# The gate of a fused MoE–attention–MoE block: transposes of raw rows, statistics first, tile counts by small products, slot table without GpSimd

**Profile.** One profiled execution on the slowest core, in us unless ns is written; L12 is line 12 of the kernel. 1 busy time (PEld: TensorE's weight loads), 2 busy tenths in 40 slices (PEclk: granted clock), 3 DMA queues, 4 the chain that ended last, 5 costly groups with the idle time before them and its releaser, 6 DMA issues. The chain is left out here.

```text
span 1434.0 us, 25704 instructions
## 1 busy us (share of the span) xinstructions
PE 1064.9 (74%) x9256; PEld 747.9 (52%) x9256; DVE 826.1 (58%) x1636; ACT 698.6 (49%) x1553; POOL 562.8 (39%) x716
## 2 busy tenths in 40 slices
PE   4425888888289949999999999991753278888850
PEld 1113777777288834555555555540721267776740
DVE  3586333333158628888888888850746933333327
ACT  4532443434256514777777777781364133334320
POOL 1254666665336531222232232241025356666630
PEclk9666999999669976999999999995876589999985
DMA  5330222222638552323543643612124022222229
GB/s 198 104 110 26 82 85 81 82 83 80 217 101 262 177 144 58 80 78 91 118 100 87 128 105 75 132 38 71 61 89 146 0 70 82 84 82 82 84 80 320
DMA packets 95735, 149.64 MB, mean 104 GB/s; under 512 B 15744, under 2 KB 65664, under 8 KB 95616
## 3 DMA queue, kind: packets, MB, share of 16 engines
q1 hardware_dynamic: 81792, 110.25, 27.5%
q0 software_dynamic: 13824, 37.77, 8.2%
HBM read 90.81 MB, written 56.89 MB: 103 GB/s over the span
## 5 line engine op out<-in xcount | busy, mean ns | idle before, releaser
L1418 ACT ACTIVATE h_prob<-h_psS 128x512 f32<-128x512 f32 x576 | 313.0, 598 | 94.6 <-PE h_psS L1343 78.5
L1443 DVE TENSOR_REDUCE h_part<-h_psM 128x2 f32<-128x1024 f32 (+3 forms) x256 | 258.2, 1023 | 28.8 <-PE h_psM L1322 17.9
L1478 POOL TENSOR_SCALAR_AFFINE_SELECT h_prob<-h_prob 128x256 f32<-128x256 f32 x256 | 99.4, 406 | 317.8 <-ACT h_prob L1418 317.8
L543 POOL DMA_INDIRECT ys<-m_y,m_slot_u x144 | 142.2, 987 | 148.6 <-ACT m_y L630 120.8
L565 PE MATMUL m_psG<-m_wgu,m_x_hi 128*128 x576 | 200.2, 429 | 0.3 <-issue 0.3
L1370 PE MATMUL h_psO<-h_prob,a_VP 128*17 128x256 f32 (+3 forms) x3072 | 188.1, 333 | 9.3 <-ACT h_OT L1409 8.8
L1322 PE MATMUL h_psM<-h_KT,h_QT 48*128 48x512 f32 (+3 forms) x768 | 166.9, 451 | 22.3 <-DMA h_QT<-a_QD 18.7
L565 PE MATMUL m_psY<-m_wdn,m_h_hi 128*128 x576 | 130.9, 309 | 65.7 <-DVE m_h_lo L653 57.1
L537 POOL DMA_INDIRECT m_xg<-xn,m_slot_u x144 | 139.7, 970 | 69.5 <-issue 37.2
L647 DVE TENSOR_TENSOR m_h<-m_act_g,m_psG 128x256 f32<-128x256 f32 x144 | 60.2, 418 | 179.6 <-ACT m_act_g L623 156.4
L623 ACT ACTIVATE m_act_g<-m_psG 128x256 f32<-128x256 f32 x144 | 56.3, 391 | 181.5 <-PE m_psG L565 157.8
(11 more groups left out here) (207 smaller groups left out, 1795.5 us busy)
## 6 DMA issues: line engine op xcount, KB each, us to landing
m_stage<-gate_up SPq DMA_DIRECT2D x16, 512.0 KB, 3.7
xn<-m_XN SPq DMA_DIRECT2D x16, 512.0 KB, 5.3
p_yg<-ys SPq DMA_DIRECT2D x16, 512.0 KB, 5.8
a_KD<-p_parts SPq DMA_DIRECT2D x32, 256.0 KB, 2.9
a_QD<-p_parts SPq DMA_DIRECT2D x32, 256.0 KB, 3.0
h_KT<-a_KD SPq DMA_DIRECT2D x64, 128.0 KB
h_QT<-a_QD SPq DMA_DIRECT2D x64, 128.0 KB
a_OD<-h_OT SPq DMA_DIRECT2D x128, 64.0 KB, 2.2
```

The costliest lines, as they stand in the source:

```text
L543: pool.indirect_dma_start(ys_d[:, :], bass.IndirectOffsetOnAxis(ap=slot_u[:, b, 1:2], axis=0), y[b % R][:, :], None).then_inc(stored[b % R ...
L1418: act.activation(prob[k % NP][:, h, :], psS[x % NS][:, :], ACT.Exp).then_inc(s_read, 1)
L1443: m = dve.tensor_reduce(out, psM[k % NM][:, :, at:at + n], AX.X, ALU.max, negate=True)
L1478: m = pool.affine_select(block, block, [[0, 2], [1, P]], ALU.is_ge, 0.0, 0, -1)
```

**Starting point.**

| what | us |
|---|---|
| median of 3 runs | 1433.89 (1433.03 to 1435.23) |
| the profiled execution, its own time | 1435.97 |
| its span in the trace | 1434.0 |
| busy: PE, DVE, ACT, POOL | 1064.9, 826.1, 698.6, 562.8 |
| first gate: DVE's first work, last work, experts' first gather | 3.65, 128.05, 129.31 |
| second gate: DVE's first work, last work | 1030.11, 1148.81 |
| first gate, ACT, copies psL to lgT (8) | 4.6 busy |
| first gate, ACT, square roots (8) | 2.3 busy |
| first gate, PE, transposes of XN (64) and scores (32) | 12.9 and 18.9 busy |

**Computes.**

```python
def _layernorm(x, axis=-1, eps=1e-05):
    m = jnp.mean(x, axis=axis, keepdims=True)
    v = jnp.var(x, axis=axis, keepdims=True)
    return (x - m) / jnp.sqrt(v + eps)
...
    logits = x @ gate_weight.T
    probs = jax.nn.softmax(logits.astype(jnp.float32), axis=-1)
    top_w, top_i = jax.lax.top_k(probs, K)
    if NORM_TOPK:
        top_w = top_w / jnp.clip(jnp.sum(top_w, -1, keepdims=True), 1e-12)
    primary_mask = jnp.zeros((E,), bool).at[top_i[:, :S].reshape(-1)].set(True)
    sim = jnp.where(primary_mask[None, :], similarity_matrix.astype(jnp.float32), -jnp.inf)
    best_j = jnp.argmax(sim, axis=-1)
    best_sim = jnp.max(sim, axis=-1)
    expert_map = jnp.where(~primary_mask & (best_sim >= THRESHOLD), best_j, ids)
    rerouted = expert_map[top_i]
...
x = x + 0.5 * _L0_ffn_ref(_layernorm(x, axis=-1), ...)
x = x + _L0_attn_ref(_layernorm(x, axis=-1), ...)
x = x + 0.5 * _L0_ffn_ref(_layernorm(x, axis=-1), ...)
```

**Patch.**

- PE transposes the rows of X themselves, not XN. The gate's weights have the mean over the channels taken off (`middle`), so that a row's mean drops out of the score; the factor 1/std is positive and alters no choice, and the gap between the two best is multiplied by it later.
- DVE measures and inverts all half groups first, with only choices(0) in between; the other choices, places and low one-hots follow. ACT's list puts the transposes' copy ahead of the root, and normal(h - 1) behind across(h - 1).
- The running counts over the tiles of a group (six adds and copies, one carry) go; eight small bf16 products on PE, with a carry of one reduction and one add per group, take their place.
- The tile number is put into the low one-hots (64 `tensor_scalar` of 128x128 in place of 8 `tensor_tensor` of 128x1024), so the product of POOL with the tile number goes. The position sum is then divided by the tile number, which costs two more operations on the slot table.
- The weights' split is cut in 24 pieces in place of 16. In the first gate the loads of x come ahead of all weights.

```diff
...
         std, rstd, shift = (sb(n, [P, NT]) for n in ("std", "rstd", "shift"))
-        oh = sb("oh", [P, NT, 2, E])
-        count, cum = sb("count", [P, NT, E]), sb("cum", [P, NT + 1, E])
-        eq, cand, rest, run1, run2 = (sb(n, [P, G, E]) for n in ("eq", "cand", "rest", "run1", "run2"))
+        middle = sb("middle", [P, CC, E])
+        oh = sb("oh", [P, NT, 2, E], BF16)
+        count, carry = sb("count", [P, NT, E], BF16), sb("carry", [P, NQ + 1, G, E], BF16)
+        eq, cand, rest = (sb(n, [P, G, E]) for n in ("eq", "cand", "rest"))
         least, top = sb("least", [P, G]), [sb(f"top{k}", [P, NT]) for k in range(2)]
-        firsts, some = sb("firsts", [P, E]), sb("some", [P, E])
+        some, firsts = sb("some", [P, E]), sb("firsts", [P, E])
         mine = sb("mine", [P, G, 2, E])
         rank = sb("rank", [P, NT, 2])
         rank_i, lo_i, hi_i = (sb(n, [P, NT, 2], I32) for n in ("rank_i", "lo_i", "hi_i"))
         lo, hi = sb("lo", [P, NT, 2]), sb("hi", [P, NT, 2])
...
-        ON_DVE = (CH - 2, CH - 1)
+        ones_b, upper_b, iota_fb = (consts[k] for k in ("ones_b", "upper_b", "iota_fb"))
         def parts(e):
-            return ((stage[e % 2][:, 0:ng], [w[:, e * ng:(e + 1) * ng] for w in wgu]),
-                    (stage[e % 2][:, ng:], [w[:, e * nd:(e + 1) * nd] for w in wdn]))
+            half = ng // 2
+            for i in range(2):
+                at = slice(i * half, (i + 1) * half)
+                yield stage[e % 2][:, at], [w[:, e * ng + i * half:e * ng + (i + 1) * half] for w in wgu]
+            yield stage[e % 2][:, ng:], [w[:, e * nd:(e + 1) * nd] for w in wdn]
+
+        def piece(h):
+
+            return h if h < 2 else h // 2 + 1
...
-                if x_d is not None:
-                    load(0)
-                    load(1)
                 sp.dma_start(gate_w[:, :, :], gate_d.rearrange("(c p) e -> p c e", p=P)).then_inc(gate_in, 16)
                 if x_d is not None:
-                    load(2)
+                    for j in range(5):
+                        load(j)
                 weights(0)
                 sp.dma_start(sim[:, :, :], sim_d.unsqueeze(0).to_broadcast([P, E, E])).then_inc(sim_in, 16)
-                if x_d is not None:
-                    load(3)
                 weights(1)
-                if x_d is not None:
-                    load(4)
                 for h in range(NH):
                     store(h)
...
             @block.tensor
             def _(pe):
                 def turn(h):
-                    pe.wait_ge(xn_done, W * (h + 1))
+                    if x_d is not None:
+                        pe.wait_ge(x_in[piece(h)], 16)
                     for c in range(CC):
                         if h >= 1:
                             pe.wait_ge(xt_done, CC * (h - 1) + c + 1)
                         for t in range(W):
-                            m = pe.transpose(psT[c][:, t * P:(t + 1) * P], XN[h % RX][:, t, c * P:(c + 1) * P], ident[:, :])
+                            m = pe.transpose(psT[c][:, t * P:(t + 1) * P], X[:, W * h + t, c * P:(c + 1) * P], ident[:, :])
                         m.then_inc(turned, 1)
...
                     for c in range(CC):
-                        m = pe.matmul(psL[0:E, :], gate_w[:, c, :], xT[h % 2][:, c, :], start=c == 0, stop=c == CC - 1)
+                        m = pe.matmul(psL[0:E, :], middle[:, c, :], xT[h % 2][:, c, :], start=c == 0, stop=c == CC - 1)
                     m.then_inc(scored, 1)
...
@@ -209,22 +209,29 @@
                     pe.wait_ge(counted, q + 1)
                     if q >= 2:
                         pe.wait_ge(placed, q - 1)
-                    out = psR[q % 2][:, 0:G * E]
-                    pe.matmul(out, consts["upper"][:, :], count[:, G * q:G * q + G, :].rearrange("p t e -> p (t e)"),
-                              start=True, stop=False)
-                    m = pe.matmul(out, consts["ones"][:, :], cum[:, G * q:G * q + G, :].rearrange("p t e -> p (t e)"),
-                                  start=False, stop=True)
+                    out = psR[q % 2]
+                    flat = lambda a: a.rearrange("p t e -> p (t e)")
+                    pe.matmul(out[:, 0:G * E], upper_b[:, :], flat(count[:, G * q:G * q + G, :]), start=True, stop=False)
+                    for j in range(1, G):
+                        pe.matmul(out[:, j * E:G * E], ones_b[:, :], flat(count[:, G * q:G * q + G - j, :]),
+                                  start=False, stop=False)
+                    m = pe.matmul(out[:, 0:G * E], ones_b[:, :], flat(carry[:, q, :, :]), start=False, stop=True)
                     if q == NQ - 1:
-                        at = G * E
-                        pe.matmul(psR[q % 2][:, at:at + E], consts["ones"][:, :], cum[:, NT, :], start=True, stop=True)
-                        m = pe.matmul(psR[q % 2][:, at + E:at + 2 * E], consts["ones"][:, :], firsts[:, :],
-                                      start=True, stop=True)
+                        pe.matmul(out[:, G * E:2 * G * E], ones_b[:, :], flat(carry[:, NQ, :, :]), start=True, stop=True)
+                        for i in range(NQ):
+                            m = pe.matmul(out[:, 2 * G * E:3 * G * E], ones_b[:, :], oh[:, G * i:G * i + G, 0, :],
+                                          start=i == 0, stop=i == NQ - 1)
                     m.then_inc(ranked, 1)
                 pe.wait_ge(gate_in, 16)
+                for c in range(CC):
+                    m = pe.matmul(psR[0][:, 0:E], consts["ones"][:, :], gate_w[:, c, :], start=c == 0, stop=c == CC - 1)
+                m.then_inc(summed, 1)
                 for h in range(NH + 2):
                     if h < NH:
                         turn(h)
+                    if h == 1:
+                        pe.wait_ge(centred, 1)
                     if 1 <= h <= NH:
                         score(h - 1)
...
                 for i in range(CH):
                     pe.wait_ge(p_made, i + 1)
-                    if i in ON_DVE:
-                        pe.wait_ge(t_dve, ON_DVE.index(i) + 1)
-                    else:
-                        pe.wait_ge(t_pool, i + 1)
-                    pe.wait_ge(lo_made, 2 * ((8 * i) // (2 * G)) + 2)
+                    pe.wait_ge(lo_made, (8 * i) // (2 * G) + 1)
                     for a in range(8):
...
                     for src, (h, _) in parts(e):
                         act.activation(h, src, ACT.Copy).then_inc(whi_done, 1)
-                deviate(0)
-                normal(0)
-                for h in range(NH + 1):
-                    if h + 1 < NH:
-                        deviate(h + 1)
+                for h in range(NH + 2):
                     if h < NH:
                         evacuate(h)
-                    if h + 1 < NH:
-                        normal(h + 1)
-                    if h >= 1:
+                        deviate(h)
+                    if 1 <= h <= NH:
                         across(h - 1)
-                    if 2 <= h:
+                        normal(h - 1)
+                    if h >= 2:
                         high(h - 2)
-                high(E - 1)
                 act.wait_ge(gap_done, 1)
                 act.activation(odds[:, :], gap[:, :], ACT.Exp).then_inc(odds_done, 1)
                 for i in range(CH):
                     act.wait_ge(hi_made, i + 1)
-                    if i >= 3:
-                        act.wait_ge(used, i - 2)
-                    act.activation(oh_tp[i % 3][:, :, 1, :], oh_hi[i % 3][:, :, :], ACT.Copy, scale=p_idx[:, 0:1]
+                    act.activation(oh_tp[i % 3][:, :, 1, :], oh_tp[i % 3][:, :, 0, :], ACT.Copy, scale=p_idx[:, 0:1]
                                    ).then_inc(p_made, 1)
...
             def _(pool):
                 for e in range(E):
                     for n, (src, (h, l)) in enumerate(parts(e)):
-                        pool.wait_ge(whi_done, 2 * e + n + 1)
+                        pool.wait_ge(whi_done, 3 * e + n + 1)
                         pool.tensor_tensor(l, src, h.bitcast(F32), ALU.subtract).then_inc(wlo_done, 1)
-                pool.wait_ge(wlo_done, 2 * E)
-                for i in range(CH):
-                    if i in ON_DVE:
-                        continue
-                    pool.wait_ge(hi_made, i + 1)
-                    if i >= 3:
-                        pool.wait_ge(used, i - 2)
-                    pool.tensor_tensor(oh_tp[i % 3][:, :, 0, :], oh_hi[i % 3][:, :, :],
-                                       cols(t_idx[:, :, :])[:, 8 * i:8 * i + 8].unsqueeze(2).to_broadcast([P, 8, NB]),
-                                       ALU.mult).then_inc(t_pool, 1)
             @block.vector
             def _(dve):
...
                     T(dve.tensor_tensor(c, oh[:, at, 0, :], oh[:, at, 1, :], ALU.add))
-                    dve.tensor_copy(a[:, 0:1, :], c[:, 0:1, :])
-                    T(dve.tensor_tensor(a[:, 1:, :], c[:, 1:, :], c[:, 0:G - 1, :], ALU.add))
-                    dve.tensor_copy(b[:, 0:2, :], a[:, 0:2, :])
```

(128 more changed lines are left out.)

**Forecast.** The prediction took ACT's own list, 45.5 us, to bound the gate. Gains of 35 + 32 + 2 x 4 = 75 us, with a few us taken off for losses, gave 1362 us, range 1340 to 1392.

**Effect.** Faster: a run takes 3.7% less time than it did.

The changed kernel takes 1381.23 us (median of 9 runs) against 1435.27 us (10 runs): the ratio is 0.9629, 95% interval 0.9616 to 0.9642, some 53 us less. The ratio is that of the fast runs alone. The profiled execution has a span of 1384.0 us against 1434.0 us. The forecast was 1362 us (1340 to 1392).

What follows compares the result with a forecast made beforehand.

Steps and rivals of the forecast that it cites:

- The freed loop: In the gates, DVE's choices delay inversions, ACT's normalizing and PE's transposes; freeing it starts the last choices 35 and 32 us earlier.
- the losses named for it: In the two gates, ACT waiting for DMA and POOL's weight work slowing DVE: 10 us or nothing, a few us taken off.
- The early inversions: In the gates, inversions come early and transposes need x alone, so ACT's own list bounds the gate: 45.5 us.
- ACT's list as the bound: In the first gate, 45.5 us of ACT work, about 3 us more and filling put the last choices near 54 to 57 us.
- The loss held back for POOL: In the gates, POOL's weight work slows DVE where they meet; with waits for DMA, 10 us of both gates or nothing.
- The stretch behind the last choices: From the last choices to the slot table, 13.4 + 16.6 us before; claimed net 4 us less a gate.
- cheaper low one-hots: Ahead of the slot table; together with the loss of POOL's products, 3.5 us less a gate.
- The division by the tile number: On the slot table, claimed to add about 0.7 us a gate.

**Why the prediction was right, and where it was off.**

The forecast was 72 us less, the measured time is 53 us less, inside the stated range of 1340 to 1392 us. The freed loop was right; what bounds the gate afterwards was not. The range owes its hit in part to its width: the losses named for it were 10 us at most, and the time came 19 us above the forecast.

**The main cause.** The kernel is 53 us faster chiefly because PE transposes raw rows, with ACT's list ordered to suit. Before, PE had to wait for ACT's normalized rows, ACT for DVE's inversion, and DVE had choices, places and one-hots of an earlier group in its list ahead of that inversion; ACT stood for 23.6 us in the first gate. With raw rows, the new orders of ACT and DVE and the new order of loads, on the kernel before, the time was 1403.2 us (-32 us) and that wait was 0.0. The counts by small products, the tile number inside the low one-hots and the slot table without POOL, put alone on the kernel before, gave 1417.8 us (-18 us). The two add up to nearly the whole.

**Which loop was cut.** The prediction said that the transposes would need x alone and that the inversions would come early, and credited both. The early inversions were not needed: the changed kernel with DVE's list in the old order took 1378.5 us, no more than the 1381.2 us with all statistics first, and ACT had no wait for the inversions in either. ACT now normalizes half group h - 1 behind the copies of h, which gives DVE slack, and no transpose waits for it. That order of ACT's is possible only with raw rows, and the two were not timed apart.

**The step that was mis-sized: ACT's list as the bound.** The prediction took ACT's 45.5 us of work as what sets the last choices, 35 + 32 = 67 us earlier in the two gates. They came 23.3 us earlier in the first gate (90.92 to 67.61 us) and, counted from the gate's start, 20.1 us earlier in the second, 43 us in all. ACT's part was right: the list ends at 60.5 us with a wait of 7.1 us in it, and the last logits are there at 56.1 us, where the prediction had the last choices at 54 to 57:

```profile
55.47 0.59 PE L205 MATMUL m_logits<-ident,m_lgT 8*128 8x8 f32 x4 [0.15 <-ACT m_lgT L278]
```

But DVE takes them up only 11.5 us later. It waits 4.76 us for ACT's last square root, starts choices(1) at 44.10 us, and then has choices(1) and (2), two places and two sets of low one-hots to do, 23.5 us, up to the last choices at 67.61. The sum should have laid DVE's list out in the same way as ACT's. Of the 24 us that are missing in the two gates, some 15 to 16 are POOL's work on that list (next paragraph); the rest is the list itself, which without POOL's subtractions reaches the last choices at 59.92 us. PE's product for the ranks of group 1 also stands ahead of the scores of the last half group, which is ACT's 7.1 us wait; it costs little, since with it gone (choices(1) moved ahead of the last two inversions, 1377.0 us) the gain was 4 us, and that comes with DVE's own idle time filled.

**The loss held back for POOL.** The prediction allowed 0 to 10 us for POOL slowing DVE and for weights arriving late, and took "a few us" off. With POOL's subtractions taken out (the low part of the weights is then left out) the kernel took 1364.4 us, 17 us less, and the gates were 8.5 and 7.4 us shorter. This one term is most of the distance between the 1362 us forecast and 1381. Waits for the weights were no cost: ACT waited 7.9 us for them in the first gate before, and about 1 us now.

**The stretch behind the last choices.** Forecast 4 us a gate, measured 5.6 and 5.4. The prediction counted on cheaper low one-hots, and they are not cheaper: 16 of 128x128 take 2.69 us where nothing disturbs them, against 2.36 us for the two of 128x1024. The gain came from the products with the tile number leaving the slot table. Beside POOL's products the low one-hots there took 4.25 us (first line, before) and take 2.69 us now:

```profile
107.30 4.25 DVE L391 TENSOR_TENSOR m_oh_lo<-iota_f,m_lo 128x1024 bf16<-128x1024 f32 x2
...
81.84 2.69 DVE L370 TENSOR_SCALAR m_oh_lo<-iota_fb,m_lo 128x128 bf16<-128x128 bf16 x16
```

Three block one-hots fell from 3.05 to 2.10 us, and DVE's own two products (1.42 us) are gone. The division by the tile number costs 0.9 us (0.7 forecast).

**Not settled.** The gates explain 53.8 us and the medians differ by 54.0, but the profiled spans differ by 50.0: the profiled execution of the changed kernel took 1385.7 us, 4.5 above its median. Its stretch behind the second gate is 288.6 us, against 285.2 before and 285.2 to 286.7 in the six experiments, where the code is the same; why it was longer in this execution is open. Neither the order of the loads nor the cut into 24 weight pieces was run by itself. The loads of x are in the first gate only, and up to the last choices that one gained 22.7 us and the second 20.1, so their order is no large part.

**What to carry to other kernels.**

When a loop between engines is cut, lay out the list of every engine for the new stretch, with its fixed order and what its first item waits for; the next bound may be the engine that caused the old waits. Feed a long chain from the rawest data that algebra allows (here a mean removed from the weights and a scale that alters no choice), and then test the new order of the lists by itself: it may be worth nothing. An engine's work "in the shadow" is not free when it runs beside another one's critical list; one run with that work taken out prices it.

**What the runs showed of the hardware.**

In the rows below a DVE instruction with two operands in SBUF, started while POOL runs a subtraction, lasts until that subtraction has ended. Timeline of DVE and POOL in the changed kernel:

```profile
46.82 2.54 POOL L306 TENSOR_TENSOR m_wgu<-m_stage,m_wgu 128x512 fp32r<-128x512 f32 x2 [1.43 <-ACT m_wgu L283]
...
48.25 1.15 DVE L349 TENSOR_TENSOR m_count<-m_oh 128x64 bf16<-128x64 bf16 x1
49.32 1.25 POOL L306 TENSOR_TENSOR m_wdn<-m_stage,m_wdn 128x512 fp32r<-128x512 f32 x1
49.44 0.27 DVE L350 TENSOR_REDUCE m_some<-m_count 128x8 f32<-128x64 bf16 x1
49.74 0.92 DVE L351 TENSOR_TENSOR m_carry<-m_carry,m_some 128x64 bf16<-128x64 bf16 x1
50.70 0.28 DVE L358 TENSOR_TENSOR m_mine<-m_oh,m_psR 128x128 f32<-128x128 bf16 x1
```

The count takes 0.19 us in the run without POOL's subtractions and 1.15 us here, and ends within 0.05 us of POOL's second piece; the carry takes 0.92 us and ends 0.1 us after the third. The reduction between them has one operand, meets POOL too, and keeps its 0.27 us. The Trainium skill states this in "SBUF — State Buffer", section "Who interferes with whom": a DVE instruction with two SBUF inputs contends with a GpSimd instruction that reads SBUF, through a port pair that is an exclusive lock, and the order of issue decides who is blocked; a reduction does not contend. The traces agree on each count. A longer DVE instruction blocks POOL in turn, in the first gate of the kernel before:

```profile
86.49 4.50 DVE L391 TENSOR_TENSOR m_oh_lo<-iota_f,m_lo 128x1024 bf16<-128x1024 f32 x2
87.17 2.74 POOL L311 TENSOR_TENSOR m_wgu<-m_stage,m_wgu 128x1024 fp32r<-128x1024 f32 x1 [1.32 <-ACT m_wgu L281]
89.88 2.24 POOL L311 TENSOR_TENSOR m_wdn<-m_stage,m_wdn 128x512 fp32r<-128x512 f32 x1
```

The last of these POOL pieces takes 1.26 us elsewhere; here it starts while DVE's second one-hot instruction runs (until 90.99 us) and takes 2.24 us.

The low one-hots of the changed kernel are `tensor_scalar` on one bf16 operand, and they were held as well: 8.98 us for 16 where POOL had six pieces in the same stretch (choices(1) moved ahead of the last two inversions), against 2.69 us. The same section says that `tensor_scalar` can enter modes that take both ports and then contends; no run here shows the mode itself. Shorter POOL pieces cap one stall (1.99 us for an expert one-hot of 128x64 beside a piece of 1024 elements in the kernel before with raw rows and the new orders alone, 1.15 us for the count beside pieces of 512), but a row of short DVE instructions is stopped again by each next piece.
